# The last partial sum written back into its product bank, and a new division of the first steps

## The edit

The last step of the second chain of `combine` writes its sum back over the product that it reads, in bank 3 of the products, instead of into `part`; `complete` reads that bank and one SBUF operand instead of two SBUF operands, and follows its `combine` at once instead of one step later. TensorE waits for `complete` before it writes bank 3 anew. `DIRECT` goes from 3 to 1: only the first 512 rows have their scales from small matmuls, groups 1 and 2 have theirs from the transposes, and their `nT` passes move to steps 5 and 11 (from 9 and 13). VectorE makes the high part of W2's third quarter too, ScalarE that of the first two only; the transfer of W2's first quarter is issued from ScalarE's queue instead of SyncE's.

```diff
-DIRECT = 3
+DIRECT = 1
...
-    node_of = {8 * h - 5: h for h in range(DIRECT, HALVES)}
-    node_of.update({4: 0, 9: 1, 13: 2})
-    direct_of = {7: 1, 13: 2}
+    node_of = {8 * h - 5: h for h in range(2, HALVES)}
+    node_of.update({4: 0, 5: 1})
...
         def wait_w2_hi(engine, q):
-            if q < 3:
+            if q < 2:
                 engine.wait_ge(w2_hi_done, q + 1)
             else:
-                engine.wait_ge(w2_hi_dve, 1)
+                engine.wait_ge(w2_hi_dve, q - 1)
...
             sp.dma_start(first_sb, first_d).then_inc(first_in, 16)
-            for q in range(4):
+            for q in range(1, 4):
...
+            act.dma_start(w2_sb[:, 0:KB], W2[0].rearrange("c (k f) -> c k f", f=F)).then_inc(w2_in[0], 16)
             act.wait_ge(first_in, 16)
             nc.scalar.copy(w1_hl[:], w1_sb).then_inc(w1_hi_done, 1)
-            for q in range(3):
+            for q in range(2):
...
+                    block = prod[q][:, F * (k % KB):F * (k % KB + 1)]
                     nc.vector.scalar_tensor_tensor(
-                        out=part[:, par, n % 2], in0=prod[q][:, F * (k % KB):F * (k % KB + 1)],
+                        out=block if n == KV - 1 else part[:, par, n % 2], in0=block,
...
-                nc.vector.tensor_tensor(mix_raw[:, tile % 2], part[:, tile % 2, 0], part[:, tile % 2, 1],
+                nc.vector.tensor_tensor(mix_raw[:, tile % 2], prod[3][:, F * (KB - 1):], part[:, tile % 2, 0],
...
-                if q == 3:
+                if q >= 2:
                     dve.wait_ge(w2_in[q], 16)
                     nc.vector.tensor_copy(w2_hi[:, w], w2_sb[:, w]).then_inc(w2_hi_dve, 1)
...
-            node_lo_of = {x + 2: h for x, h in scales_of.items()}
-            node_lo_of.update({taken(8 + 4 * h) + 1: h for h in range(DIRECT)})
-            direct_at = {burst_at(1) + 1: 1, burst_at(4) + 1: 2}
+            node_lo_of = {x + 2: h for x, h in scales_of.items() if h > 2}
+            node_lo_of.update({taken(8 + 4 * h) + 1: h for h in range(3)})
...
-                if x in direct_at:
-                    direct_scales(direct_at[x])
...
-                if x - 1 in burst_of:
-                    complete(burst_of[x - 1])
                 if x in burst_of:
                     combine(burst_of[x], 2)
                     combine(burst_of[x], 3)
+                    complete(burst_of[x])
...
                     pe.wait_ge(added, KV * (tile - 1) + KB * (q - 1))
+                    if q == 3:
+                        pe.wait_ge(summed, tile)
...
-                if j in direct_of:
-                    make_direct(direct_of[j])
```

## What the kernel has to compute

```python
# x: 8192 x 128, adj: 8192 x 8192 (float32); W1: 128 x 16, W2: 16 x 128 x 128, b: 16 x 128
node = x @ W1
hw = einsum('nc,kcf->nkf', x, W2)
mix = einsum('nk,nkf->nf', node, hw)
y = x + relu(adj @ mix + node @ b)
out = layernorm(y, axis=-1, eps=1e-05)
```

## The kernel as it stood

| what | value |
|---|---|
| median of three runs | 910.58 us |
| the profiled execution, its span | 910.5 us, 908.7 us |
| TensorE (PE) busy | 898.5 us, 99% of the span |
| VectorE (DVE), ScalarE (ACT), GpSimd (POOL) busy | 854.0, 727.1, 283.4 us |
| chain that ended last, PE's share | 95% |
| 10 to 40 us: PE, DVE, ACT, POOL busy of 30 us | 29.18, 26.85, 27.83, 26.67 |
| 100 to 600 us: PE, DVE busy of 500 us | 500.00, 471.66 |
| PE waits at line 822 for ACT / for DVE (all of the span) | 1.6 us once / 1.1 us in two |
| idle time of PE after 26 us and before 62 us | 0.69 us at 34.96, 0.45 at 44.28, 0.22 at 46.35 |
| line 559 (reduction of a direct group) on DVE | 0.29 us each |
| line 616 (`complete`) at 53.99 us | 0.28 us |
| granted clock of PE | full (1.00) in every stretch up to 890 us |

### Its profile

How to read it: one execution, slowest core, us unless ns; L and a number is a source line. 1 busy time by engine, 2 the same in 40 slices (tenths; PEclk the granted TensorE clock), 3 DMA queues, 4 the chain that set the end, 5 groups by cost and what they waited for, 6 DMA issues and landing times.

```text
span 908.7 us, 12943 instructions
## 1 busy us (share of the span) xinstructions
PE 898.5 (99%) x4001; PEld 739.2 (81%) x4001; DVE 854.0 (94%) x1413; ACT 727.1 (80%) x1262; POOL 283.4 (31%) x258
## 2 busy tenths in 40 slices
PE   8999999999999999999999999999999999999997
PEld 6788888888888888888888888888888888888886
DVE  6999999999999999999999989889999999999997
ACT  7988889887777777777777877777788788788784
POOL 5775655454424425342345242223000000000000
PEclk9999999999999999999999999999999999999999
DMA  8276786686887887787878777778999999999992
GB/s 292 76 279 252 266 305 253 252 323 268 318 314 281 298 314 291 284 307 283 312 282 306 287 292 295 293 281 345 401 375 402 418 395 401 415 401 408 412 397 87
DMA packets 44852, 283.04 MB, mean 311 GB/s; under 512 B 4976, under 2 KB 5488, under 8 KB 12016
## 3 DMA queue, kind: packets, MB, share of 16 engines
q1 hardware_dynamic: 42336, 278.09, 79.9%
q10 hardware_dynamic: 2448, 4.13, 1.2%
HBM read 278.00 MB, written 4.19 MB: 311 GB/s over the span
## 4 chain that ended last, share of the span: by engine, by line
PE 95%; DVE 3%; ACT 1%; issue 1%; DMA 1%; SPq 0%; DVEq 0%
PE bank L869 25%; PE bank L864 25%; PE bank L866 25%; PE bank L822 6%; PE bank L826 6%; PE bank L823 6%; DVE part L602 1%; PE bank L921 1%; PE bank L780 1%; DVE lo_ring L548 1%; DMA acc_sb<-W 1%; PE bank L909 0%; ACT hi_ring L457 0%; DVE mix_raw L616 0%; ACT o_sb L500 0%
## 5 line engine op out<-in xcount | busy, mean ns | idle before, releaser
L548 DVE TENSOR_TENSOR lo_ring<-a_ring,hi_ring 128x1024 fp32r<-128x1024 f32 x512 | 611.3, 1232 | 35.5 <-ACT hi_ring L457 34.0
L457 ACT CAST hi_ring<-a_ring 128x1024 fp32r<-128x1024 f32 x512 | 530.5, 1057 | 114.6 <-PE bank L869 114.1
L864 PE MATMUL bank<-hi_ring,mix_lo 128*128 128x512 f32 x1018 | 397.5, 390 | 0.0
L866 PE MATMUL bank<-hi_ring,mix_hi 128*128 128x512 f32 x1018 | 396.1, 389 | 0.0
L869 PE MATMUL bank<-lo_ring,mix_hi 128*128 128x512 f32 x1018 | 313.6, 389 | 0.2 <-DVE lo_ring L548 0.2
L869 PEld LDWEIGHTS bank<-lo_ring,mix_hi 128*128 128x128 f32 x1018 | 191.0, 188 | 40.4 <-DVE lo_ring L548 0.6
L866 PEld LDWEIGHTS bank<-hi_ring,mix_hi 128*128 128x128 f32 x1018 | 191.2, 188 | 39.2
L864 PEld LDWEIGHTS bank<-hi_ring,mix_lo 128*128 128x128 f32 x1018 | 191.2, 188 | 39.2
L367 POOL TENSOR_TENSOR scaled<-scaled 128x512 f32<-128x512 f32 x64 | 83.6, 1306 | 336.0 <-DVE lo_ring L548 322.0
L438 ACT ACTIVATE scaled<-bank,node 128x128 f32<-128x128 f32 x512 | 146.2, 372 | 18.8 <-PE bank L826 15.7
L602 DVE SCALAR_TENSOR_TENSOR part<-bank,node,part 128x128 f32<-128x128 f32 x384 | 104.7, 340 | 0.2
(11 more groups left out here) (63 smaller groups left out, 280.9 us busy)
## 6 DMA issues: line engine op xcount, KB each, us to landing
a_ring<-adj SPq DMA_DIRECT2D x256, 1024.0 KB, 5.7
x_blk<-x_rows SPq DMA_DIRECT2D x16, 256.0 KB, 5.3
xT<-x_cols SPq DMA_DIRECT2D x15, 256.0 KB, 5.0
out<-o_sb ACTq DMA_DIRECT2D x15, 256.0 KB, 7.5
acc_sb<-W SPq DMA_DIRECT2D x4, 256.0 KB, 4.4
acc_sb<-first SPq DMA_DIRECT2D x1, 320.0 KB, 3.2
out<-o_sb ACTq DMA_DIRECT2D x1, 128.0 KB, 1.7
acc_sb<-b SPq DMA_DIRECT2D x1, 64.0 KB, 2.6
```

Source lines behind the costliest of these rows:

```text
L457: nc.scalar.copy(hi_ring[:, x % RING], a_ring[:, i % AR, 2 * (x % 2):2 * (x % 2) + 2]).then_inc(hi_done, 1)
L548: nc.vector.tensor_tensor(lo_ring[:, x % RING], a_ring[:, i % AR, 2 * (x % 2):2 * (x % 2) + 2], hi_ring[:, x % RING], ALU.subtract).then_i ...
L864: nc.tensor.matmul(sums, mix_lo[:, slot(t + n)], hi_ring[:, s, n], start=(x == first[u] and n == 0), stop=False)
L866: nc.tensor.matmul(sums, mix_hi[:, slot(t + n)], hi_ring[:, s, n], start=False, stop=False)
```

## A guess before measuring

The prediction took TensorE to bound the kernel: it could be 2.7 us ahead, and VectorE's pace in the start-up would let it keep about 2, so 910.6 - 2.0 = 908.6 us, range 907.6 to 909.8.

## On the chip

The edit hardly moved the run time (+0.24%).

The kernel after takes 912.49 us (median of ten, 911.12 to 913.73) against 910.21 us before (ten, 909.70 to 910.88): slower by 2.3 us, ratio 1.0024 with a 95% interval of 1.0015 to 1.0032. The forecast was 908.6 us.

The account below looks back on a forecast made before the run.

Parts of the forecast that it names:

- TensorE bounds the kernel, and what happens in the first 46 us shifts the end: TensorE has no idle time from 100 to 600 us, so earlier gains or losses shift the end equally.
- ScalarE casts one quarter of W2 less, so its scaling starts 1.1 us sooner: At 7.25 us: without ScalarE's cast of W2's third quarter, the scaling TensorE awaits starts about 1.1 us sooner.
- Two groups of small matmuls less, 1.6 us of TensorE: Start-up: two direct groups removed, each occupying TensorE 0.8 us, together save 1.6 us.
- VectorE pays 2.6 us for the transposes and gets 3 us from shorter joins: VectorE, 20 to 46 us: transposes add 2.6 us; a PSUM operand saves some 3 us over tiles 2 to 7.
- The prediction's 1.6 us for a set: On VectorE, each set of transposes with its addition takes about 1.6 us, in place of a 0.29 us reduction.
- 1.5 us sooner: VectorE at 35 us: about 1.5 us ahead, from 1.1 earlier start, minus 2.6 transposes, plus 3 joins.
- the wait for bank 3: Steady stage: TensorE waits 0.28 us per join at some 53 tiles, 15 us, about 923 us; slower's chance 0.07.

## Looking back

### Why the prediction was wrong

The kernel became 2.3 us slower (912.49 against 910.21 us), where 2 us faster was forecast. The main cause is the new way to the scales of 1024 rows: transposes on VectorE in place of small matmuls on TensorE cost 1.70 us. The other loss is the start, 1.25 us by the medians below, where TensorE ran at half its rate in the profiled execution of the kernel after, and, to judge by the times, in most of the others too. By medians the way back is: with two more warm-up matmuls 912.49 became 911.24 us (-1.25); with the small matmuls for these rows back as well, and their passes at the old places, 909.54 us (-1.70); taking away the rest of the change from there gives the kernel before with the same warm-up, 910.04 us (+0.50), and 910.21 us with its own. The 1.70 us is the firmest of these: the two ratios to the kernel before, 1.0012 (1.0003 to 1.0022) and 0.9993 (0.9984 to 1.0002), do not overlap, and all executions of the one are longer than all of the other.

**TensorE bounds the kernel, and what happens in the first 46 us shifts the end: right.** TensorE has no idle time from 60 to 600 us before or after, and a delay of 2.78 us in the product that starts at 59.66 us before was 3.0 us of the span.

**ScalarE casts one quarter of W2 less, so its scaling starts 1.1 us sooner: the first step that failed, by what it took as unchanged.** In the kernel after the scaling starts at 8.74 us, 0.96 us later than before (7.78). The saved cast itself is about what was said: with nine warm-up matmuls, at full rate, the scaling starts at 7.45 us, 0.33 us sooner than before, although the first transfer landed 0.70 us later. But the same change issues W2's first quarter at 0.81 us from ScalarE's queue, beside the transfer of the first rows and W1, which all else waits for. That one landed at 4.65 us instead of 4.02, read from the start of VectorE's cast; in the eight profiles it landed at 3.73 to 4.02 us with all of W2 on SyncE's queue and at 4.43 to 4.85 us with the first quarter on ScalarE's. The Trainium skill, "DMA: Bandwidth & Descriptors", section "Issuing engines are not separate DMA queues", says that transfers issued from several engines run on the same 16 DMA engines and interleave; the trace agrees, since the earlier issue of one delayed the other by 0.4 to 1.1 us. With the quarter back on SyncE's queue the kernel took 911.79 us, 0.7 less, with overlapping intervals.

Then came the rate. In the profile of the kernel after TensorE ran at 1.2 GHz (0.43 us from one 512-column matmul to the next, against 0.24) to 12.3 us, and the fifth product came at 12.67 us instead of 10.52. With two more warm-up matmuls, and the first transfer as late, TensorE ran at full rate and the fifth product came at 10.19 us. What raises the rate early is not settled, and that the change brought the half rate is not shown. The seven warm-up matmuls, which wait for no transfer, already differ; in order, the kernel before, the kernel after, and the kernel after with one pass moved to step 13:

```profile
1.25 2.97 PE L800 MATMUL bank<-part 128*128 128x512 bf16 x7 [1.25 <-DVE part L701]
...
1.25 3.17 PE L797 MATMUL bank<-part 128*128 128x512 bf16 x7 [1.25 <-DVE part L702]
...
1.25 3.11 PE L797 MATMUL bank<-part 128*128 128x512 bf16 x7 [1.25 <-DVE part L702]
```

The seventh ends sooner in the first and the third, and in these two TensorE is at full rate when its real work begins. Idle time behind the warm-up does not decide it: in the third TensorE was idle for 0.92 us and began at full rate, and with W2 on SyncE's queue it went on without a gap at 4.47 us and stayed slow to 10.2 us. The third also fell back to half rate from 7.5 to about 11 us. The Trainium skill, "TensorE: Matmul & The Clock Gate", section "Part 1: The HAM clock gate", has two rates, the half one by default, and says that one kernel shows different numbers of slow matmuls from run to run; the traces agree, with 2.97, 3.11 and 3.17 us for the same seven matmuls.

**Two groups of small matmuls less, 1.6 us of TensorE: right in sign, and spent.** Where the first of these groups stood, TensorE catches up 0.62 us of the 0.8 (from 2.21 us late at the 12th product to 1.59 at the 13th), and the gain is gone at the waits behind 26 us.

**VectorE pays 2.6 us for the transposes and gets 3 us from shorter joins: the step that decided, by the size of its first term.** The joins (the addition of VectorE's two chains) did fall to 0.29 us each, from 5.8 us for the first eight to 2.3, a gain of 3.4; that term was right. But a set of transposes is 1.35 us, and the addition behind it, which reads two SBUF operands, takes 0.68 us beside GpSimd. The prediction's 1.6 us for a set leaves the addition about 0.25 us, as in the row at 41.62 us of the kernel before (0.23), where GpSimd ran nothing. So the second set holds VectorE from 27.58 to 29.74 us, 2.16 us in place of 0.29. For the two groups together that is 3.7 us with nine warm-up matmuls, where both additions took about 0.7 us, and 3.2 in the profile of the kernel after, where the first took 0.23. So joins and transposes about cancel, and VectorE, which already set the pace at 35 us, gives TensorE nothing. The start of the sums that release TensorE there, in the kernel before and, below, in the kernel after with nine warm-up matmuls at full rate:

```profile
33.69 0.61 DVE L602 SCALAR_TENSOR_TENSOR part<-bank,node,folded_sum 128x128 f32<-128x128 f32 x2
...
34.14 0.61 DVE L603 SCALAR_TENSOR_TENSOR part<-bank,node,folded_sum 128x128 f32<-128x128 f32 x2
```

They begin 0.45 us later, where 1.5 us sooner was forecast, and TensorE's product behind them is late by the same 0.45 us (35.41 against 34.96). Of the 1.95 us between forecast and row, the transposes are 1.1 (3.7 for 2.6) and the start 0.8 (0.33 for 1.1); the joins had given 2.9 by then, close to the 3 forecast. With the small matmuls back TensorE has 1.6 us more to do, VectorE waits for it (0.56, 0.45 and 0.65 us) instead of the other way round, and the kernel is 1.7 us faster.

The prediction also took the pass at step 11 as free. TensorE waits 0.97 us there. Its operands' last low part on GpSimd is made from 26.29 us on, and in three executions (the kernel after, W2 on SyncE's queue, nine warm-up matmuls) the pass starts 0.55 to 0.56 us behind that row's start; that it waits for this part is inferred, as the profile names no releaser. Moved back to step 13 the pass no longer waited, but TensorE then waited 1.38 us for VectorE and the kernel took 912.05 us: the wait only moved.

**Slower was given a chance of 0.07, by the wait for bank 3 above all: it came, but not that way.** No wait of that kind shows in the steady stage, and with everything of that part kept the kernel reached 909.54 us. It became slower by ways that the prediction did not name.

What remains open: what decides the rate at the start; 0.5 us in favour of the rest of the change (909.54 against 910.04 us), which is within the intervals; and how often each kernel starts at half rate, which was not counted, only read from the spread of the times.

### What to carry to other kernels

Before work is moved off the engine that bounds the kernel, look at who sets the pace in that very stage: in this start-up VectorE did, and 1.6 us less on TensorE bought by 3.7 us more on VectorE made the kernel 1.7 us slower. Take the price of an instruction from a row in which the other engines are as busy as they will be: the addition cost 0.23 us beside an idle GpSimd and 0.68 us beside a busy one. A transfer issued earlier on another queue can delay the one on which everything waits, here by 0.4 to 1.1 us; check the landing of the critical transfer, not of the moved one. When the executions of a kernel lie in groups a microsecond apart, profile more than one and compare the distance of the first matmuls before a difference is put down to the edit.

### What the runs showed of the hardware

The column of the granted clock does not show TensorE's rate at the start: in the kernel after it reads 1.00 for the stretch from 7.5 to 9 us, in which matmuls of 512 columns start 0.43 us apart, while in the run with the pass at step 13 it reads 0.53 for the same stretch, after a time at full rate. In the kernel before it reads 1.00 in the first 4 us as well, where the warm-up matmuls take about 0.42 us each (seven in 2.97 us). The distance between matmuls has to be read.

Nine warm-up matmuls do not make sure of the full rate: one profiled execution with nine of them had it from the first product, and another, with the small matmuls of two groups back, was at half rate to about 9.5 us.

VectorE's join of two 128 x 128 sums took up to 1.37 us with both operands in SBUF while GpSimd was at work, and 0.29 us with one of them in PSUM. Its length is set by GpSimd's instruction beside it. Two rows of GpSimd and one of VectorE in the kernel before, the first beside the join of 1.37 us at 21.83 us:

```profile
21.76 1.29 POOL L367 TENSOR_TENSOR scaled<-scaled 128x512 f32<-128x512 f32 x1
...
31.49 1.29 POOL L367 TENSOR_TENSOR scaled<-scaled 128x512 f32<-128x512 f32 x1
32.10 0.83 DVE L616 TENSOR_TENSOR mix_raw<-part 128x128 f32<-128x128 f32 x1
```

The two joins end at 23.20 and 32.93 us, each 0.15 us behind the end of GpSimd's instruction (23.05 and 32.78). The same holds, within 0.02 us, for all seven joins of the kernel before between 14 and 37 us, which took 0.38 to 1.37 us; so the rows show a join that ends when GpSimd's instruction has, not one that runs slower by a factor. With one operand in PSUM it took 0.29 us beside the same instructions of GpSimd. GpSimd's instruction can be the one that is held: its 128 x 128 subtraction for `xT_lo`, 0.46 us at 17.30 us, took 5.10 us at 52.91 us, where VectorE ran its subtractions of two SBUF operands (`lo_ring`) from 52.86 to 57.69 us with hardly a gap, and the join at 53.99 us took 0.28 us. VectorE's 128 x 64 addition from SBUF alone ended 0.08 or 0.09 us behind GpSimd's instruction in the five profiled cases in which it took 0.64 to 0.71 us, and took 0.22 to 0.23 us where GpSimd was idle or within 0.1 us of an instruction's end. The Trainium skill, "VectorE: DVE Perf Modes", section "Two Vector instructions with no wait between them", notes that the second SBUF read of such an instruction is shared with GpSimd; these rows agree.
